# Slot mask and halving adds of the edge attributes moved from VectorE to GpSimd, with the last sum one panel later

## The edit

The slot mask and the three halving adds (float32, 1320, 660, 330 and 165 values in each partition) become GpSimd instructions, in the same buffers. GpSimd issues the gather of panel o + 1 and then runs the four steps of panel o. VectorE keeps the sum of the last five slots, and takes that of panel o - 1 in panel o, behind the first one-hot step.

```diff
--- before.py
+++ after.py
@@ -634,14 +634,31 @@
                 @block.gpsimd
                 def _(pool):
                     with pool.If(way(pool)):
-                        for o in range(NPAN):
+                        def attributes(o):
                             if o >= 2:
                                 pool.wait_ge(eas_ready, o - 1)
                             pool.indirect_dma_start(eg[:, o % 2, :, :].rearrange("p s f -> p (s f)"), None, ea,
                                                     bass.IndirectOffsetOnAxis(ap=first_of[:, o:o + 1], axis=0)).then_inc(eg_got[o % 2], 16)
+
+                        def slot_sums(o):
+                            e = eg[:, o % 2, :, :]
+                            pool.wait_ge(eg_got[o % 2], 16 * (o // 2 + 1))
+                            nc.gpsimd.tensor_tensor(e, e, held[:, o, :].unsqueeze(2).to_broadcast([P, LE, EA1]), ALU.mult
+                                                    ).then_inc(eg_link, 1)
+                            for n in range(1, 4):
+                                w = LE >> n
+                                pool.wait_ge(eg_link, 4 * o + n)
+                                nc.gpsimd.tensor_tensor(e[:, 0:w, :], e[:, 0:w, :], e[:, w:2 * w, :], ALU.add).then_inc(eg_link, 1)
+
+                        attributes(0)
+                        pool.wait_ge(held_ready, 1)
+                        for o in range(NPAN):
+                            if o + 1 < NPAN:
+                                attributes(o + 1)
                             if 4 <= o < 4 + NJ:
                                 pool.indirect_dma_start(gpairs[:, o - 4, :, :].rearrange("p t k -> p (t k)"), None, pairs,
                                                         bass.IndirectOffsetOnAxis(ap=gidx[:, o - 4:o - 3], axis=0)).then_inc(pairs_in, 16)
+                            slot_sums(o)
                         pool.wait_ge(pairs_in, 16 * NJ)
                     with pool.Else():
                         listing.gpsimd(pool)
@@ -673,22 +690,12 @@
                                                     iota2[:, 0:P, :].unsqueeze(1).to_broadcast([P, BG // 2, P, 2]), ALU.is_equal
                                                     ).then_inc(hot_ready, 1)
 
-                        def ea_step(o, n):
-                            e = eg[:, o % 2, :, :]
-                            if n == 0:
-                                dve.wait_ge(eg_got[o % 2], 16 * (o // 2 + 1))
-                                nc.vector.tensor_tensor(e, e, held[:, o, :].unsqueeze(2).to_broadcast([P, LE, EA1]), ALU.mult
-                                                        ).then_inc(eg_link, 1)
-                            elif n < 4:
-                                w = LE >> n
-                                dve.wait_ge(eg_link, 4 * o + n)
-                                nc.vector.tensor_tensor(e[:, 0:w, :], e[:, 0:w, :], e[:, w:2 * w, :], ALU.add).then_inc(eg_link, 1)
-                            else:
-                                dve.wait_ge(eg_link, 4 * o + 4)
-                                if o >= 2:
-                                    dve.wait_ge(easT_ps, o - 1)
-                                nc.vector.tensor_reduce(eas[:, o % 2, :], e[:, 0:LE >> 3, :].rearrange("p s f -> p f s"), AX.X, ALU.add
-                                                        ).then_inc(eas_ready, 1)
+                        def attribute_sums(o):
+                            dve.wait_ge(eg_link, 4 * o + 4)
+                            if o >= 2:
+                                dve.wait_ge(easT_ps, o - 1)
+                            nc.vector.tensor_reduce(eas[:, o % 2, :], eg[:, o % 2, 0:LE >> 3, :].rearrange("p s f -> p f s"), AX.X, ALU.add
+                                                    ).then_inc(eas_ready, 1)
 
                         def add_up(o, n):
                             got = bank[4 + o % 2]
@@ -714,17 +721,16 @@
                                                             deg_of[:, 0:NB].unsqueeze(2).to_broadcast([P, NB, LE]), ALU.is_lt
                                                             ).then_inc(held_ready, 1)
                                     dve.wait_ge(held_ready, 1)
-                                ea_step(o, 0)
+                                if o:
+                                    attribute_sums(o - 1)
                                 one_hots(4 * o + 1)
-                                ea_step(o, 1)
                                 one_hots(4 * o + 2)
-                                ea_step(o, 2)
                                 if o >= 2:
                                     add_up(o - 2, 0)
-                                ea_step(o, 3)
                                 one_hots(4 * o + 3)
-                                ea_step(o, 4)
-                            elif o >= 2:
+                            else:
+                                if o == NPAN:
+                                    attribute_sums(o - 1)
                                 add_up(o - 2, 0)
                             if o >= 2:
                                 add_up(o - 2, 1)
```

## The computation

```python
# first layer (x: n_nodes x 128, edge_attr: n_edges x 32, dst sorted)
for l in range(3):
    m = jnp.concatenate([x[src], x[dst], edge_attr], axis=1)
    m = jnp.einsum('ef,hf->eh', m, Wm[l]) + bm[l]
    x = jax.ops.segment_sum(m, dst, num_segments=n_nodes)
    x = jax.nn.leaky_relu(x, negative_slope=0.01)
x = jax.nn.leaky_relu(x, negative_slope=0.01)
# around it: x = layernorm(x + first(x)); x = layernorm(x + attention(x))
```

## Where the time went without the edit

| | before |
|---|---|
| time, median of 3 | 1780.01 us (1779.45 to 1782.97) |
| profiled execution: its own time, span | 1780.12 us, 1778.4 us |
| busy over the span: TensorE, VectorE, ScalarE, GpSimd | 91%, 66%, 51%, 21% |
| the same from 400 to 500 us, inside the build | 95.67%, 99.66%, 74.92%, 9.23% |
| granted TensorE clock, whole run and inside the build | 0.96, 1.00 |

### Its profile

One profiled execution on the slowest core, in us unless ns is written; L12 is line 12 of the kernel. 1 busy time (PEld: TensorE's weight loads), 2 busy tenths in 40 slices (PEclk: granted clock), 3 DMA queues, 4 the chain that ended last, 5 costly groups with the idle time before them and its releaser, 6 DMA issues. The chain is left out here.

```text
span 1778.4 us, 31214 instructions
## 1 busy us (share of the span) xinstructions
PE 1619.3 (91%) x11427; PEld 1116.1 (63%) x11427; DVE 1177.8 (66%) x2419; ACT 910.7 (51%) x1787; POOL 371.5 (21%) x334
## 2 busy tenths in 40 slices
PE   5499999999999799999979999998189999999995
PEld 4377777777777344444444444444078888888884
DVE  7899999999998201100022333333689999999996
ACT  3377777777776300000021111111479888888885
POOL 6222201000010000000000000000027666665660
PEclk9689999999999899999989999999589999999998
DMA  3166565656655887888569888982587766766661
GB/s 132 55 222 246 216 246 212 241 223 229 236 219 216 290 274 252 256 272 252 172 230 297 282 272 272 285 270 78 189 245 230 228 206 213 223 215 209 200 200 51
DMA packets 193010, 393.58 MB, mean 221 GB/s; under 512 B 11593, under 2 KB 171927, under 8 KB 186224
## 3 DMA queue, kind: packets, MB, share of 16 engines
q1 hardware_dynamic: 140756, 306.33, 50.7%
q0 software_dynamic: 19424, 66.16, 12.2%
q10 hardware_dynamic: 32700, 19.37, 3.6%
HBM read 296.88 MB, written 94.92 MB: 220 GB/s over the span
## 5 line engine op out<-in xcount | busy, mean ns | idle before, releaser
L1191 PE MATMUL wide<-l_piece,l_x_hi 128*128 128x512 f16 (+1 forms) x1274 | 460.9, 369 | 7.6 <-DMA l_piece<-counts 7.6
L1193 PE MATMUL wide<-l_piece,l_x_lo 128*128 128x512 f16 (+1 forms) x1274 | 460.3, 369 | 0.0
L1651 POOL DMA_INDIRECT acc<-weighted_rows,edge_pairs x196 | 230.6, 1177 | 906.0 <-DMA weighted_rows<-att_wh 768.4
L1856 PE MATMUL bank<-att_wh,shared 128*128 128x258 f16 x2352 | 396.4, 274 | 0.0
L795 ACT CAST count_stage<-wide 128x784 f16<-128x784 f32 x392 | 318.1, 813 | 140.1 <-PE wide L746 138.1
L1856 PE MATMUL wide<-att_wh,shared 128*128 128x258 f16 x1274 | 336.3, 275 | 38.6 <-DVE shared L1730 33.9
L1913 ACT ACTIVATE att_steps<-feat,att_steep_src 128x384 bf16<-128x384 f32 (+1 forms) x637 | 325.8, 589 | 30.6 <-DVE shared L1730 30.1
L760 PE MATMUL bank<-zs,count_stage 128*128 128x256 f16 x2401 | 334.0, 273 | 0.0
L1856 PEld LDWEIGHTS bank<-att_wh,shared 128*128 128x128 f16 x2352 | 230.6, 98 | 31.2
L760 PEld LDWEIGHTS bank<-zs,count_stage 128*128 128x128 f16 x2401 | 230.9, 97 | 26.2
L746 PE MATMUL wide<-shared 128*128 128x196 f16 x1568 | 206.8, 254 | 31.3 <-DVE shared L672 23.4
(11 more groups left out here) (250 smaller groups left out, 1507.7 us busy)
## 6 DMA issues: line engine op xcount, KB each, us to landing
l_piece<-counts SPq DMA_DIRECT2D x168, 896.0 KB, 4.9
counts<-count_stage SPq DMA_DIRECT2D x49, 1568.0 KB, 7.0
shared<-counts SPq DMA_DIRECT2D x84, 672.0 KB, 4.4
weighted_rows<-att_wh SPq DMA_DIRECT2D x7, 906.5 KB, 12.0
table_h<-l_hrow ACTq DMA_DIRECT2D x12, 264.0 KB, 3.7
l_piece<-counts SPq DMA_DIRECT2D x14, 224.0 KB, 2.5
acc<-weighted_rows,edge_pairs POOLq DMA_INDIRECT x196, 3.8
shared<-in_x ACTq DMA_DIRECT2D x12, 256.0 KB, 5.9
```

The lines of the kernel that those rows point to most:

```text
L1191: nc.tensor.matmul(bank[v][:, 0:n * P], x_hi[:, blk_h, :], moving, start=(blk_h == 0), stop=False)
L1193: mm = nc.tensor.matmul(bank[v][:, 0:n * P], x_lo[:, blk_h, :], moving, start=False, stop=(blk_h == NB - 1))
L1651: pool.indirect_dma_start(edge_row(i).bitcast(I32), None, wtab, bass.IndirectOffsetOnAxis(ap=gpairs[:, j, t, 0:1].bitcast(U32), axis=0)).t ...
L1856: mm = nc.tensor.matmul(bank[2 * (d + 1) + kind][:, 0:2 * HE], masks[:, s % NV, kind, d, h, :], wh[:, b, kind * 2 * HE:(kind + 1) * 2 * HE ...
```

## On the chip

The kernel now needs 4.5% more time.

| | before | after |
|---|---|---|
| time, median | 1780.36 us (1779.45 to 1782.97) | 1860.44 us (1859.64 to 1861.11) |
| ratio to before | | 1.0447, 95% interval 1.0429 to 1.0465 |
| span of the profiled execution | 1778.4 us | 1857.9 us |
| one panel of the build | 9.99 us | 11.56 us |

The change makes the kernel 80 us slower. The loss lies in the build. The sum of a panel's last five slots is the one instruction that VectorE runs once a panel in both kernels, so its first and last start time the build.

A forecast was written before the change was run, and what follows sets the result against it. VectorE was taken to bound the build: its 6.3 us of two-input work plus GpSimd's 5.5 us make 11.8 us a panel against 9.94. 1.9 us by 49 panels is 93 us more: 1873 us, range 1765 to 1940.

The forecast's parts named there:

- TensorE's own floor: Build: TensorE's time a panel without its 1.4 us wait for one-hots, near 8.6 us; it would bound at 8.6 to 8.9.
- case for engines that overlap freely: Build: VectorE and GpSimd don't hold each other up, TensorE bounds the panel, about 1728 us; faster was given 0.22.
- What VectorE is rid of: Build, VectorE: one mask of 1522 ns and three adds of 548 ns leave, about 2.9 us a panel without overlaps.
- The main cause: Build: VectorE's two-input one-hots and GpSimd's reads of SBUF exclude each other, each holding the other for a whole instruction.
- VectorE's 6.3 us of two-input work: Build, VectorE: work with two SBUF inputs, 6.3 us a panel, to be added to GpSimd's; the one-hots are about 6.0.
- GpSimd's term: Build, GpSimd: 2475 float32 values in each partition with two streams read, estimated 5 to 6 us, 5.5 in the sum.

## Afterwards

### Why the prediction was right in direction and close in size

The prediction was 1873 us, from 1765 to 1940; measured were 1860.44 us. Its direction and its mechanism hold; two of its terms were off and partly made up for each other.

**What bounds the build.** It said that VectorE does, with TensorE's own floor at 8.6 to 8.9 us a panel. Confirmed: with GpSimd's four steps left out, a panel takes 8.86 us and TensorE is busy for 100 of 100 us; the kernel takes 1725.72 us. The prediction's case for engines that overlap freely was 1728 us; that case was rightly sized, and didn't come about.

**What VectorE is rid of.** It said about 2.9 us a panel without overlaps. Measured: a panel takes 9.99 us before, with VectorE busy for 99.66% of the time, and VectorE is busy 7.16 us a panel in the kernel without the four steps: 2.83 us less. The prediction put the panel before at 9.94 us, a slip of 0.05 us.

**The main cause: a GpSimd instruction that reads SBUF and a VectorE instruction with two SBUF inputs don't run at the same time.** The prediction said so without a row that showed it. The runs show it. With GpSimd writing the same buffer by four iotas a panel, 4.9 us in all, and reading nothing, the one-hots stayed at 968 and 685 ns and the kernel took 1726.76 us. With four copies of the same size, which read one input, the one-hots took 1358 and 1182 ns and the kernel 1855.19 us (one execution). In the changed kernel they take 1616 and 1100 ns, and a one-hot that met the mask ended 0.85 us after the mask's end, with some 2.6 us lost. That two inputs from SBUF are what counts on VectorE's side is read from its instructions side by side, as no run changed their inputs alone: where GpSimd only masks, the VectorE step with two inputs from SBUF that stands against the mask took 1.83 us in place of 0.29 in 47 of 49 panels, and the two steps just ahead of it, with one large SBUF input, stayed at 0.43 and 0.27 us. The Trainium skill, "SBUF — State Buffer", section "Who interferes with whom", states this as an exclusive hold by whoever is first, for the whole instruction, between a VectorE instruction with two SBUF inputs and a GpSimd one that reads. These traces agree as to which instructions contend and that the loser stands still, and with its exception for a VectorE instruction with at most one SBUF input: such steps, among them the sum of the last slots at 440 ns, kept their durations. Who is first they don't show: the mask that held a one-hot up is recorded 0.34 us behind that one-hot's start.

**The size of the block.** The prediction took 5.5 us of GpSimd reads a panel, added VectorE's 6.3 us of two-input work, and let the rest of VectorE's work, about 0.7 us, vanish beside GpSimd: 11.8 us a panel and 93 us in all. Measured: 11.56 us a panel and 80 us. From the mean durations, changed kernel less the kernel without the four steps, VectorE is blocked for (1616 - 968) x 4 + (1100 - 685) x 4 + (492 - 292) ns = 4.45 us a panel. With its own 7.16 us that is 11.61 us, the measured period within 0.05 us. So the step that missed is the size of GpSimd's term, 5.5 us in the sum and 4.45 us in effect. It was worked out from an iota's 0.91 ns a value, times a little over two: 2.2 ns a value, where the mask took 2.41 us for 1320 values, 1.8 ns. By estimate from one panel the four steps need 4.8 us for themselves, some 0.35 us more than they cost VectorE. The other miss went the other way: the sum counted VectorE's one-input work as hidden, while in the trace of the changed kernel from 100 to 640 us its three steps of this kind (440, 337 and 275 ns) run beside the mask or an add for only 0.35 us a panel in the mean. That the total came within 13 us is in part luck, as the two misses of about 1.05 and 0.85 us a panel offset each other. The clock was not quite unchanged either: TensorE was granted 0.97 and 0.93 in two stretches of the build, against 1.00 before. That cost little, as VectorE waited for TensorE for 2.2 us in all from 100 to 640 us.

**The balance.** 4.45 us lost to the block against 2.83 us of work removed is 1.62 us a panel, 78 us over 48 panels; between the first and the last panel's sum the trace has 75.8 us more. The order of the work has no part in it: with the last sum alone taken one panel later the kernel took 1781.8 us, ratio 1.0006 (0.9996 to 1.0015).

**What an overlap would have to look like.** With the mask alone on GpSimd the kernel took 1780.04 us, no difference (ratio 1.0016, 0.9986 to 1.0046), where I had expected 1805 to 1830. By estimate from its end the mask got in just as VectorE came to two steps with one large SBUF input, and VectorE lost 1.5 of the mask's 2.4 us, as much as it had been rid of. Two of that kernel's ten executions took 1802.71 and 1805.83 us, for a reason that stays open. The block costs only what of it falls on two-input work.

### What to carry to other kernels

The change was slower because VectorE, which bounds the build, stood still for 4.45 us a panel beside GpSimd's reads and was rid of only 2.83 us. Before elementwise work goes from a saturated VectorE to GpSimd, list which of VectorE's remaining instructions read two inputs from SBUF, and add GpSimd's reading time to theirs as if they were on one engine; the move pays only if GpSimd's duration, less what falls on one-input steps, is shorter than VectorE's for the same work (here 4.45 us against 2.83). A blocked instruction looks busy: an engine that stays at 99% busy while its instruction count per 100 us falls, with equal instructions of very different durations, is the sign to look for, since VectorE's own list of waits shows next to nothing. Work of GpSimd that only writes was free beside such a VectorE.

### What was not expected of the hardware

- Who blocks whom is not always decided in turns. In the changed kernel GpSimd's adds and the one-hots alternate. In the kernel with the mask alone, the mask, recorded from 303.32 us, is let in only at about 304.84 us, past the change from one one-hot to the next at 304.31 us. It fared alike in the 47 panels from the third on, however early it was recorded: by its end, it got in only where VectorE came to a step with one SBUF input. No run here tells what decides it; a record's start may lie ahead of the moment at which GpSimd asks for its data.
- A GpSimd copy of 1320 float32 values is recorded with 1.29 us where nothing holds it up, and an iota that only writes as many takes 1.23 us. They last nearly as long, yet four copies cost VectorE 4.4 us in the panel looked at, and four iotas cost it nothing.
- TensorE's granted clock in the build fell a little, 1.00 being its level of 2.4 GHz: 0.97 and 0.93 from 200 to 300 and 300 to 400 us, where it was busy 81 and 84 of 100 us, against 1.00 and 96 of 100 us before. Its busy share alone doesn't tell when: in the kernel with the copies it had 1.00 from 200 to 300 us at 81 of 100 us, and 0.95 in the next 100 us at 83. It cost little here: VectorE, which bounds the changed build, waited for TensorE for 2.2 us in all from 100 to 640 us.
